# A new order of the same work at three seams of an attention and expert kernel

**Trace summary.** The page is one execution under the profiler, slowest core; times in us unless marked ns, Lnnn a source line. Parts: engine busy times, 40 slices in busy tenths (PEclk is TensorE's granted clock), DMA queues, the critical chain, the costliest instruction groups (busy, mean ns, idle before and its releaser), DMA issues.

```text
span 242.0 us, 7325 instructions
## 1 busy us (share of the span) xinstructions
PE 213.3 (88%) x1771; PEld 199.7 (83%) x1771; DVE 161.5 (67%) x733; ACT 152.3 (63%) x524; POOL 160.5 (66%) x188
## 2 busy tenths in 40 slices
PE   6786998999998789999999999999999999999700
PEld 5465777778786678999999999999999999999600
DVE  2759798887978848784677545454454545779883
ACT  2867777779675464665767676667776677766300
POOL 6535554878678878577747777777777777744620
PEclk9997999999999999999999999999999999999975
DMA  5685458389611463211542424433223328900857
GB/s 159 172 225 161 137 154 257 135 234 253 166 65 37 101 132 83 68 51 56 130 108 74 145 81 114 114 98 88 85 89 83 95 71 245 343 26 23 225 183 214
DMA packets 36968, 31.94 MB, mean 132 GB/s; under 512 B 4593, under 2 KB 31539, under 8 KB 36928
## 3 DMA queue, kind: packets, MB, share of 16 engines
q1 hardware_dynamic: 32608, 22.95, 35.2%
q0 software_dynamic: 4320, 8.53, 10.2%
HBM read 20.22 MB, written 11.70 MB: 132 GB/s over the span
## 4 chain that ended last, share of the span: by engine, by line
PE 74%; DVE 10%; DMA 5%; ACT 5%; issue 2%; SPq 2%; POOL 1%; DVEq 1%; POOLq 0%; ACTq 0%
PE bank L1100 26%; PE bank L1112 25%; PE bank L1006 3%; PE bank L1093 3%; DMA xs<-in_x 3%; PE bank L1027 3%; PE bank L1007 2%; PE bank L993 2%; PE bank L959 2%; DVE al L666 2%; PE bank L974 2%; PE bank L979 2%; DMA eout<-ys,dst 2%; ACT alT L468 1%; DVE st L602 1%
## 5 line engine op out<-in xcount | busy, mean ns | idle before, releaser
L552 ACT ACTIVATE hid<-bank,binT 128x128 f32<-128x128 f32 x284 | 81.2, 368 | 45.8 <-PE bank L1100 45.7
L417 POOL DMA_INDIRECT eout<-ys,dst x71 | 70.5, 993 | 27.0 <-issue 13.5
L410 POOL DMA_INDIRECT slots<-rows,slot x64 | 62.9, 983 | 24.9 <-issue 17.1
L1100 PE MATMUL bank<-xT,wi_t 128*128 128x128 f32 x568 | 75.2, 275 | 1.1 <-DVE wi_t L826 1.1
L1112 PE MATMUL bank<-wo,hid 128*128 x568 | 75.3, 276 | 0.4 <-DVE ys L841 0.4
L1100 PEld LDWEIGHTS bank<-xT,wi_t 128*128 128x128 f32 x568 | 69.1, 192 | 1.2 <-ACT xT L542 1.2
L1112 PEld LDWEIGHTS bank<-wo,hid 128*128 128x128 f32 x568 | 68.9, 192 | 0.8 <-issue 0.8
L826 DVE COPY wi_t<-wi 128x512 f32 x71 | 32.1, 453 | 20.1 <-issue 15.6
L841 DVE TENSOR_TENSOR ys<-bank,boutb 128x128 f32<-128x128 f32 x71 | 20.7, 291 | 32.8 <-PE bank L1112 29.5
L542 ACT ACTIVATE xT<-bank 128x128 f32<-128x128 f32 x71 | 20.8, 293 | 1.6 <-PE bank L1093 1.6
L1093 PE MATMUL bank<-ident,xin 128*128 128x128 f32 x71 | 19.4, 273 | 0.6 <-ACT xT L542 0.6
(11 more groups left out here) (139 smaller groups left out, 272.1 us busy)
## 6 DMA issues: line engine op xcount, KB each, us to landing
xin<-slots SPq DMA_DIRECT2D x71, 66.0 KB, 1.9
yb<-eout SPq DMA_DIRECT2D x7, 512.0 KB, 5.9
xs<-in_x SPq DMA_DIRECT2D x8, 256.0 KB, 3.1
enc<-in_ctx SPq DMA_DIRECT2D x8, 256.0 KB, 4.1
gs<-gauss_d SPq DMA_DIRECT2D x8, 256.0 KB, 4.8
wi<-in_w_in SPq DMA_DIRECT2D x4, 512.0 KB, 6.0
wo<-in_w_out SPq DMA_DIRECT2D x4, 512.0 KB, 7.2
eout<-ys,dst POOLq DMA_INDIRECT x71, 2.4
```

The source lines that it names most:

```text
L410: g.indirect_dma_start(slots, bass.IndirectOffsetOnAxis(ap=slot[:, n, j:j + 1], axis=0), rows[:, n, :], None).then_inc(s_scat[c], 16)
L417: g.indirect_dma_start(eout, bass.IndirectOffsetOnAxis(ap=dst[a][:, :], axis=0), ys[a][:, :], None, bounds_check=NROWS - 1, oob_is_err=Fal ...
L552: ins = sc.activation(hid[t % 3][:, c, :], p_H[t % 2][:, c * P:(c + 1) * P], ACT.Gelu, bias=binT[:, bass.ds(ev * MC + c, 1)])
L1100: ins = mm(p_H[t % 2][:, c * P:(c + 1) * P], wi_t[t % 3][:, c * P:(c + 1) * P], xT[t % 2][:, :], start=True, stop=True)
```

**Starting point.**

| | before |
|---|---|
| median of 3 runs (lowest to highest) | 242.94 us (242.69 to 243.96) |
| profiled execution: time, span | 243.72 us, 242.0 us |
| busy: PE, VectorE, ScalarE, POOL | 213.3, 161.5, 152.3, 160.5 us |
| share of the chain that ended last: PE, VectorE, DMA, ScalarE | 74%, 10%, 5%, 5% |
| PE busy in 15 to 20 us, 75 to 85 us, 110 to 220 us | 2.50 of 5, 7.06 of 10, 110 of 110 us |
| granted clock in 15 to 20, 20 to 25, 25 to 30 us | 1.00, 0.66, 1.00 |

**Reference program.**

```python
# x, ctx (32,128,128); pt, lens (32,); E = 8 experts, the best K = 2 of each token
h = layernorm(x)
score = where(mask(pt, lens), -1e9, einsum('nqh,hk,nlk->nql', h, W_a, ctx))
align = softmax(score, axis=2) * exp(-(idx - pt)**2 / 128)
x = x + tanh(concat([align @ ctx, h], axis=2) @ W_c.T)
t = layernorm(x)
combine = softmax_of_top2(t @ W_gate)          # weight of each token for each expert
for e in range(8):
    y = gelu(t @ W_in[e] + b_in[e]) @ W_out[e] + b_out[e]
    out = out + combine[..., e, None] * y
x = x + out
```

**Change tried.** No operation on data is added or taken away except in the warm-up of TensorE (24 transposes become 12 and 4). VectorE does the statistics of groups 3 to 6 behind the weights of the step, not ahead, and the first two weight copies ahead of the second plan, which moves into the first tile with its picks. Of the scatters 7, 6 and 6 stand between POOL's inverse roots of groups 3 to 6, not 6, 6 and 6. Early loads stand in another order. At the end the loads of groups 5 and 6 are issued ahead of the store of groups 0 to 2, and three additions are made in each tile from the second on, up to 40. TensorE takes the tokens of group 6 ahead of the outputs of group 7 in the second tile.

```diff
...
             sp.dma_start(lenc[:, :], lens.rearrange("(b o) -> b o", o=1)).then_inc(s_win, 16)
             load_x(1)
             load_ctx(1)
+            load_x(2)
             sp.wait_ge(s_g, 1)
             sp.dma_start(gauss_d, gauss[:, :]).then_inc(s_wst, 16)
-            load_x(2)
             load_x(3)
-            sp.dma_start(wg[:, :], w_gate).then_inc(s_wg, 16)
-            sp.dma_start(bin_r[:, :], b_in.rearrange("e (c m) -> (e c) m", m=P)).then_inc(s_bin, 16)
             sp.wait_ge(s_wst, 16)
             load_window(0)
+            sp.dma_start(bin_r[:, :], b_in.rearrange("e (c m) -> (e c) m", m=P)).then_inc(s_bin, 16)
+            sp.dma_start(wg[:, :], w_gate).then_inc(s_wg, 16)
+            load_x(4)
+            load_ctx(2)
             load_window(1)
-            load_ctx(2)
-            load_x(4)
             load_x(5)
             load_ctx(3)
             load_x(6)
...
                 if EARLY <= t < EARLY + GF:
                     load_y(t - EARLY)
                 load_tile(t)
-            sp.wait_ge(s_f, 3)
-            store_out(0, 3)
             wait_stores(T3)
             for g in range(GF, GC):
                 load_y(g)
+            sp.wait_ge(s_f, 3)
+            store_out(0, 3)
             sp.wait_ge(s_f, GF)
             store_out(3, GF)
             wait_stores(T)
...
             mask_rows(1)
             rstd1(2, 3)
             mask_rows(2)
+            mask_rows(3)
             rstd1(3, 5)
-            mask_rows(3)
             mask_rows(4)
+            mask_rows(5)
+            rstd2(0)
             rstd1(5, 7)
-            rstd2(0)
-            mask_rows(5)
+            mask_rows(6)
             rstd1(7, 8)
-            mask_rows(6)
             mask_rows(7)
             rstd2(1)
             scatter(0, 0, 4)
...
             scatter(1, 0, 2)
             rstd2(3)
             scatter(1, 2, 8)
+            scatter(2, 0, 1)
             rstd2(4)
-            scatter(2, 0, 6)
+            scatter(2, 1, 7)
             rstd2(5)
-            scatter(2, 6, 8)
-            scatter(3, 0, 4)
+            scatter(2, 7, 8)
+            scatter(3, 0, 5)
             rstd2(6)
-            scatter(3, 4, 12)
+            scatter(3, 5, 12)
             rstd2(7)
             scatter(3, 12, 16)
             scatter(4, 0, 16)
...
                 if t == 0:
                     evac(alT[:, :, :], p_alT[:, :], "Tal", "alc", NG - 1)
                 elif t == 1:
+                    token_copy(NG - 2)
                     tanhs(NG - 1)
-                    token_copy(NG - 2)
                     logit_copy(NG - 2)
                 elif t == 8:
                     token_copy(NG - 1)
...
                 dve.wait_ge(q["S"], st + 1)
                 v.tensor_reduce(nmax[:, a, :], p_S[:, :].rearrange("p (b l) -> p b l", b=GB), AX, ALU.max,
                                 negate=True).then_inc(q["nmx"], 1)
-                if st < 3:
-                    stats1(2 * st + 3)
+                if st == 2:
+                    stats1(NG - 1)
                 if st in RANKS:
                     place(RANKS[st])
                 if g2 >= 0:
                     norm2(g2)
-                if st < 2:
-                    stats1(2 * st + 4)
                 if st == 6:
                     spread(0, T1, 1)
                 dve.wait_ge(q["exp"], st + 1)
...
                     ins = v.scalar_tensor_tensor(al[:, b, :], ex[:, b, :], rinv[:, a, b:b + 1], gs[:, a, b, :],
                                                  ALU.mult, ALU.mult)
                 ins.then_inc(q["al"], 1)
+                if st == 0:
+                    stats1(3)
+                    stats1(4)
                 if g1 >= 0:
                     add_x1(g1)
                     stats2(g1)
+                if st == 1:
+                    stats1(5)
+                    stats1(6)
                 if st == 5:
                     table_op(1, 9)
                     pick(3, 0, GB)
...
                     find(c, b0)
                     mark(c)
                 if st == 7:
-                    pick(4, 0, GB)
-                    find(4, 0, GB)
-                if st == 7:
-                    plan_b()
                     dve.wait_ge(s_wi, 16 * WPC)
                     copy_wi(0)
                     copy_wi(1)
...
                     copy_wi(u + 2)
                 if u < T:
                     find_rows(u)
-                if u == 1:
+                if u == 0:
+                    pick(4, 0, GB)
+                    find(4, 0, GB)
+                    plan_b()
+                elif u == 1:
                     add_x1(NG - 1)
                     stats2(NG - 1)
                 elif u == 2:
...
                     v.tensor_scalar(wt[:, 0, :], th[:, :], 0.5, 0.5, ALU.mult, ALU.add).then_inc(s_wt, 1)
                     v.tensor_scalar(wt[:, 1, :], th[:, :], -0.5, 0.5, ALU.mult, ALU.add).then_inc(s_wt, 1)
                 elif u >= 60:
-                    for _ in range(2 if u < 66 else 3):
-                        combine(done)
-                        done += 1
+                    for _ in range(2 if u == 60 else 3):
+                        if done < GF * GB * K:
+                            combine(done)
+                            done += 1
             while done < GC * GB * K:
                 combine(done)
                 done += 1
...
             pe.wait_ge(s_wo, 16 * WPC)
             pe.wait_ge(q["exp"], NG)
             pe.wait_ge(q["Vc"], NG)
-            warm_up(24, bank[2])
+            pe.wait_ge(q["x1"], NG - 1)
+            warm_up(12, bank[2])
             x_transpose(0)
             x_transpose(1)
+            warm_up(4, bank[6])
             for u in range(T + 2):
                 if u < T:
                     up(u)
...
                 if u == 0:
                     weights(NG - 1)
                 elif u == 1:
+                    gate_tokens(NG - 2)
                     outputs(NG - 1)
-                    gate_tokens(NG - 2)
                     gate(NG - 2)
                 elif u == 3:
                     pe.wait_ge(q["alc"], NG)
```

**Outcome.** The edit cost 2.0% of the run time.

The changed kernel took 247.43 us (median of 4, 247.11 to 248.23) where the kernel before took 242.81 us beside it: ratio 1.0199, 95% interval 1.0137 to 1.026. So it is slower; whether by more or less than 2% these runs leave open. Ratios and intervals compare fast runs alone; of the four runs with the statistics put back one was slow, and without it their median of 241.42 us is 241.03 us. The profiled execution took 247.11 us, its span is 245.4 us (before: 243.72 and 242.0 us).

What follows compares the result with a forecast made beforehand. TensorE is never idle from 110 to 220 us, so only the first steps, change-over and tail move the end: 0.8 + 2.7 + 1.0 = 4.5 us, some maybe lost, giving about 238.8 us, range 236.8 to 241.0 us.

Steps and rivals of the forecast that it cites:

- 0.8 us in the first steps: First steps: weights start near 15.6 us instead of 19.17 us, the next maximum near 20 us against 20.42 us; counted 0.8 us.
- 2.7 us at the change-over: Change-over to the expert tiles: first weight copy ahead of the plan, first product at about 82.2 us; 2.4 to 3 us, taken 2.7.
- 1 us in the tail: Tail: loads ahead of the store remove VectorE's wait for late loads, until 231.29 us, and some scatter traffic; counted 1 us.
- I count 0.8 us, with some of the idle stretch of TensorE and its low clock filled: First steps: 0.8 us from the sooner second maximum, with part of TensorE's idle stretch and low clock filled.
- the second maximum, forecast near 20 us: First steps: after 1.4 us of weights and 2.9 us of statistics, twice, the maximum comes near 20 us against 20.42 us.
- The wait of 2.85 us for the fifth x load: First steps: VectorE stands 2.85 us for this load before statistics preceding the first weights, which start 3.5 us sooner behind the change.
- all of it passed on to the end: Change-over: the whole 2.7 us won at the first expert product reaches the end of the kernel.
- remove this and some traffic beside the last scatter: Tail: loads ahead of the store remove VectorE's wait for late loads and some traffic beside the last scatter; 1 us.
- The forecast's way to be slower: Early steps and tail: statistics delay maxima and normalisations about 1.5 us each, store collides with last half loads; 244.5 us, slower 0.03.
- the tail's store: Tail, second half of the way to be slower: the store collides with the last half loads; 244.5 us with the early delays.

**Why the prediction was wrong.**

The forecast was 238.8 us, faster by 0.8 us in the first steps, 2.7 us at the change-over and 1 us in the tail. The kernel took 247.43 us, 1.0199 times the time before (1.0137 to 1.026).

**The main cause is the new place of VectorE's statistics.** Moved alone into the kernel before, they made it 247.99 us (ratio 1.0199, 1.0144 to 1.0254), as slow as the whole change; put back alone in the changed kernel, they made it 241.42 us, faster than before (0.989). In the old place VectorE works on them while ScalarE does the exponentials, which it would wait for anyway. In the new place it idles 2.23 and 1.57 us there, and then does four statistics, 5.6 us, between the weights and the next maxima (VectorE takes one maximum of the scores in each step). The third maximum starts at 28.92 us with the change, at 28.99 us in the kernel before, and at 24.40 us with the change but the statistics back.

**The failed step: "I count 0.8 us, with some of the idle stretch of TensorE and its low clock filled".** The sum followed VectorE to the second maximum, forecast near 20 us and measured at 19.30 us, and stopped. The two statistics that step 1 gets in the same way, and that stand ahead of the third maximum, were not added; with them the 1.1 us won at the second maximum were gone at the third. And the idle stretch was not filled but moved: in 15 to 20 us TensorE was busy 4.64 us, not 2.50 us, and the granted clock in 20 to 25 us was 1.00, not 0.66, but TensorE, whose inputs now came earlier, ran ahead and then waited 5.19 us for rows in one block. Behind it the granted clock was 0.59 in 30 to 35 us and 0.50 in 35 to 40 us, 1.2 GHz of 2.4, and the fourth maximum came 3.4 us later than before. With 40 idle transposes in that block, and VectorE's order as changed, the clock stayed at 1.00, that maximum was back at 38.57 us, and the time at 245.10 us: without this low clock the kernel is 2.3 us faster. The Trainium skill's page "TensorE: Matmul & The Clock Gate", section "What's actually happening", says that the throttled state is the default and activity releases it; the trace agrees, 0.50 behind the idle block and 1.00 where it was filled.

**The wait of 2.85 us for the fifth x load** was to be gained by working on the weights first. It needed no new place of the statistics: with the loads and POOL's first operations in their new order and the statistics in the old place, those of group 4 started at 14.30 us without a wait. The load was issued at 10.20 us, not 11.06 us, and landed 3.9 us behind its issue, not 6.4 us. That points to the order of the loads; POOL's order was not tried separately.

**The change-over: right mechanism, too large.** The step was that the first expert product comes 2.7 us sooner, since its weight copy no longer stands behind the plan. It did come 2 us sooner after the last of the eight maxima, but the plan that made way for it was pushed ahead of the last addition to x and the first bias, and TensorE waited 2.28 us there, against 0.42 us before. Alone in the kernel before, the change-over made 241.73 us of 243.31 us, 1.6 us (0.993, 0.9894 to 0.9966), not 2.7 us. The term "all of it passed on to the end" failed: VectorE's list had the same length, only in another order.

**The tail: the sign was wrong.** The step was that loads ahead of the store would "remove this and some traffic beside the last scatter". They did remove VectorE's break, and this break had let POOL's last scatter through. With 18 additions in an unbroken row of 4.81 us the last scatter took POOL 4.16 us instead of 1.27 us and landed 5.27 us behind its start, not 4.08 us. With the old order of store, loads and additions at the end the time was 245.87 us, 1.6 us less; with nothing but a break put into the additions, and loads and store as changed, the scatter took 0.98 us and the time was 245.38 us, 2.05 us less.

The parts add up: 4.8 us lost by the statistics, 1.6 us won at the change-over, 1.6 us lost in the tail, 4.8 us, where 4.6 us were measured. That leaves about nothing for the new order of the loads, whose gain does not show while the statistics stand behind the weights. The change without its statistics and its tail was not run; from 241.42 us with the statistics back, less 1.6 us for the tail, an estimate is 239.8 us.

The forecast's way to be slower, with a chance of 0.03, named the statistics behind the weights as the place, but not the way: they were to delay every early maximum by 1.5 us, and up to the third none came later than before. The idle block and the low clock did it. Its other half, the tail's store, was not what held the last scatter up: with the store as changed and a break in the additions the scatter was quick.

**What to carry to other kernels.**

Work that fills an engine's wait for another engine may cost nothing where it stands; before you move it behind a wait that looks long, follow that engine's whole list over two rounds of the loop, and ask whether the wait (here a load) can go by itself. A gain on one engine can gather a second engine's idle time into one block, and the price is then the work at a low clock behind it, even where the block itself costs nothing, as here. Before you remove a pause at the end, look at what another engine does in it.

**What the runs showed of the hardware that was not expected.**

POOL's last scatter ended 0.84 to 0.86 us behind the first break in VectorE's row of additions in each of the seven profiles without the added break: the additions break at 230.56 us and the scatter ends at 231.41 us before the change, 235.15 and 236.00 us with it, 229.06 and 229.92 us with the statistics back, and the other four are alike. So this scatter does not slow down beside the additions, it stands still until they stop. Not every scatter does: the one ahead of it in the changed kernel began at 230.51 us, 0.17 us into the same row, and took 1.03 us. Why only the last is held is open.

The additions read two operands from SBUF. The Trainium skill's page "SBUF — State Buffer", section "SBUF: two separate sides", says that a DMA issued from POOL looks blocked while VectorE, in a two-port mode, holds a port pair that the two share, since POOL can't write its descriptors; the traces show a scatter that looks blocked, 4.16 us with the row and 0.98 us with the break. Its section "Who interferes with whom" lists copies, casts and scalar operations as those that hold the pair, says that an operation with two inputs from SBUF gets in the way of a POOL operation that reads SBUF and not of one that only writes it, and infers that additions of two tensors don't hold up descriptors. For the additions of this kernel, with a scalar factor and two SBUF operands, the runs show that they can hold a scatter up. This scatter takes its row numbers from SBUF, and whether that reading or the writing of descriptors was held no run tells.

TensorE at the clock of 0.50 does eight products in 1.87 to 1.92 us, against 1.05 to 1.06 us at 1.00. In two of six profiles with the new change-over it fell to 0.50 behind a wait of 2.45 or 2.46 us as well, and the fifth tile was slow.
